# Expert weights written by indirect DMAs into a DRAM scratch instead of by masks on VectorE and GpSimd

### Which function is being tuned?

```python
x = x + xattn(layernorm(x), ctx)          # 16 heads, 77 context rows
h = layernorm(x)
q = (h @ Wq).reshape(b, t, 2, 4, 64)
sim = einsum('btphn,hkpn->pbthk', q, keys)        # 2 x 4 heads x 64 keys
sc, ix = top_k(sim, 8)                            # 8 keys of each half
all_sc = sx[..., :, None] + sy[..., None, :]      # 64 candidates of a head
all_ix = ixx[..., :, None] * 64 + ixy[..., None, :]
scores, pk = top_k(all_sc, 8)
idx = take_along_axis(all_ix, pk)                 # 4 x 8 experts of 2048; numbers past 2047 clamp
w = silu(einsum('btd,bthkd->bthk', h, down_embed[idx])) * softmax(scores)
experts = einsum('bthk,bthkd->btd', w, up_embed[idx])
out = x + silu(h @ Wg + bg) * (h @ Wu + bu) @ Wd + bd + experts
```

### What does the change do?

A dense scratch in DRAM (experts x tokens, two copies taking turns) is cleared by a DMA from a tile of zeros. Retrieval works out, for each token, 32 expert numbers and weights, adds the weights of repeated numbers, sends the repeats to spare rows, and makes 32 target addresses. GpSimd's queue then issues 32 indirect DMAs for each tile of 128 tokens, each of which writes 128 fp32 values. An expert block reads its 128x512 part of the scratch into its ring slot, so TensorE's transposes of it go. All 16 MLP blocks of a step come first, then the 16 of experts; attention of the next step is laid over blocks 1 to 17, retrieval over 18 to 31. The ring has 4 slots, the projection comes two blocks after the gate, and gate and hidden tiles have three copies. The low parts of the weight pieces, the bias rows and the normalising of the attention, which GpSimd did, are VectorE's.

```diff
-RING = 3
+RING = 4
+LAG = 2
+DEEP = LAG + 1
+ORDER = [(MLP, j) for j in range(FB)] + [(EXPERT, j) for j in range(EB)]
...
         if i == 0:
-            for k, (what, x) in enumerate(RETRIEVE):
-                at[0][k // 6][(k % 6) // 2].append((what, x, 0))
+            lay(0, RETRIEVE, 0, 0, 8)
         if i + 1 < NST:
-            todo = ATTEND + RETRIEVE
...
+            lay(i, ATTEND, i + 1, 8 if i == 0 else 1, 20 if i == 0 else 18)
+            lay(i, RETRIEVE, i + 1, 20 if i == 0 else 18, NB)
...
# SyncE's queue
+            def clear(i):
+                if i >= 2:
+                    for s in range(RING):
+                        e.wait_ge(d_dense[s], 16 * denses((i - 1) * NB - RING + s))
+                else:
+                    e.wait_ge(s_zeros, 1)
+                e.dma_start(dense_dram[i % 2][0:NEXP, :].rearrange("(m p) t -> p m t", p=P),
+                            zeros[:, :].unsqueeze(1).to_broadcast([P, EB, ST])).then_inc(d_zero[i % 2], 16)
+            def fill_dense(n):
+                if n < NB * NST and block(n)[0] == EXPERT:
+                    s, (kind, j), i = n % RING, block(n), n // NB
+                    if j == 0:
+                        e.wait_ge(d_scatter[i % 2], 16 * TT * HT * (i // 2 + 1))
...
+                    e.dma_start(f(ring[s][:, DENSE:DENSE + ST]),
+                                dense_dram[i % 2][j * P:(j + 1) * P, :]).then_inc(d_dense[s], 16)
...
-                if n:
-                    fill_second(n + RING - 1)
+                if n >= LAG:
+                    fill_second(n + RING - LAG)
+                fill_dense(n + RING - 1)
+                if m == 1 and 0 < i < NST - 1:
+                    clear(i + 1)
...
# TensorE
-                else:
-                    e.wait_ge(s_dense, i * EB + j + 1)
-                    flips(e, 5, [dense[j % 2][:, t * P:(t + 1) * P] for t in range(TT)]).then_inc(s_dense_turned, 1)
...
-                if n:
-                    project(n - 1)
+                if n >= LAG:
+                    project(n - LAG)
...
# VectorE, retrieval from part 4 on (before: one-hots, bounds and codes of all keys, and the spread below)
+                    step(e.tensor_tensor(onehot[:, :, :], ranks[:, :, :],
+                                         digits_f[:, :].unsqueeze(2).to_broadcast([P, 2 * HT, TOP]), ALU.is_equal))
...
+                    step(e.tensor_reduce(keys_of[:, :], onehot[:, :, :], AX.X, ALU.add))
...
+                if part == 6:
+                    step(e.tensor_tensor(same[:, :, :], number[:, :].unsqueeze(2).to_broadcast([P, HT, HT]),
+                                         number[:, :].unsqueeze(1).to_broadcast([P, HT, HT]), ALU.is_equal))
+                    e.wait_ge(s_ret, steps[0])
+                    step(e.tensor_tensor(shares[:, :, :], same[:, :, :],
+                                         weight[:, :].unsqueeze(1).to_broadcast([P, HT, HT]), ALU.mult))
+                    step(e.tensor_tensor(same[:, :, :], same[:, :, :], earlier[:, :, :], ALU.mult))
+                if part == 7:
                     if i >= 2:
...
+                        e.wait_ge(d_scatter[i % 2], 16 * TT * HT * (i // 2))
+                    step(e.tensor_reduce(repeats[:, :], same[:, :, :], AX.X, ALU.add))
+                    step(e.tensor_tensor(best[:, :], spare[:, :], number[:, :], ALU.subtract))
+                    step(e.tensor_reduce(summed[:, i % 2, t, :], shares[:, :, :], AX.X, ALU.add))
...
+                    e.tensor_scalar(target[:, i % 2, t, :], number[:, :], float(ST), token[:, t:t + 1],
+                                    ALU.mult, ALU.add).then_inc(s_target, 1)
...
-            def spread(i, j, q):
...
-                        e.tensor_tensor(shaped(kept[1 + (h - HALF) * 2 + j % 2]), code(h), by_first(bounds, h),
-                                        ALU.is_gt).then_inc(s_kept, 1)
...
-                    did("spread", s_spread, e.tensor_tensor(v4, shaped(kept[0]), by_first(firsts, h), ALU.mult))
...
+                else:
+                    e.wait_ge(d_dense[n % RING], 16 * denses(n))
+                    e.tensor_tensor(g[:, :], f(ring[n % RING][:, DENSE:DENSE + ST]), g[:, :], ALU.mult).then_inc(s_hidden, 1)
...
# GpSimd, after its constants: the whole of its work (before: half of the spread, pieces, bias rows, normalising)
+            for i in range(NST):
+                flat = dense_dram[i % 2].rearrange("e t -> (e t)").unsqueeze(1)
+                e.wait_ge(d_zero[i % 2], 16 * (i // 2 + 1))
+                for t in range(TT):
+                    e.wait_ge(s_target, i * TT + t + 1)
+                    for r in range(HT):
+                        e.indirect_dma_start(
+                            flat, bass.IndirectOffsetOnAxis(ap=target[:, i % 2, t, r:r + 1], axis=0),
+                            summed[:, i % 2, t, r:r + 1], None).then_inc(d_scatter[i % 2], 16)
```

More of the change, by code:

```diff
@@ L35 @@
 SLOT = SECOND + 2 * D
-FAR = -3.0e38
+DENSE = 2 * D
 HT, HC = H * TOP, H * TOP * TOP
[L38 to L46, removed]
+ORDER = [(MLP, j) for j in range(FB)] + [(EXPERT, j) for j in range(EB)]
 def block(n):
-    return (FIRST if n < NB else LATER)[n % NB]
+    return ORDER[n % NB]
 ATTEND = [("load", 0)] + [("stat", t) for t in range(TT)] + [("norm1", 0)]
@@ L64, with lay @@
 RETRIEVE.insert(2 * PARTS + 1, ("nextx", 0))
-PIECES = 5
 def places():
     at = [[[[] for _ in range(3)] for _ in range(NB)] for _ in range(NST)]
+    def lay(i, stages, tile, start, stop):
+        free = [(n, p) for n in range(start, stop) for p in range(3)]
+        for k, (what, x) in enumerate(stages):
+            n, p = free[k * len(free) // len(stages)]
+            at[i][n][p].append((what, x, tile))
     for i in range(NST):
         if i == 0:
-            for k, (what, x) in enumerate(RETRIEVE):
-                at[0][k // 6][(k % 6) // 2].append((what, x, 0))
+            lay(0, RETRIEVE, 0, 0, 8)
         if i + 1 < NST:
-            todo = ATTEND + RETRIEVE
[L77 to L85, removed]
-                else:
[L87 to L91, removed]
+            lay(i, ATTEND, i + 1, 8 if i == 0 else 1, 20 if i == 0 else 18)
+            lay(i, RETRIEVE, i + 1, 20 if i == 0 else 18, NB)
     return at
@@ L122, in program @@
         x1_dram = nc.dram_tensor("x1_scratch", (2, P, TT, D), f32).ap()
+        dense_dram = [nc.dram_tensor(f"dense_scratch{i}", (NEXP + HT, ST), f32).ap() for i in range(2)]
         ident = sb("ident", [P, P])
@@ L175, in program @@
         zn = [sb(f"zn{i}", [P, D]) for i in range(2)]
[L176 to L186, removed]
+        gate = [sb(f"gate{i}", [P, ST]) for i in range(DEEP)]
+        hidH = [sb(f"hid{i}H", [P, ST], f32r) for i in range(DEEP)]
+        hidL = [sb(f"hid{i}L", [P, ST], f32r) for i in range(DEEP)]
         stats = sb("stats", [P, 2, 6])
@@ L190, in program @@
         mx, den, rden = (sb(n, [P, NH]) for n in ("mx", "den", "rden"))
+        u32 = mybir.dt.uint32
         top = sb("top", [P, 2 * HT])
-        index = sb("index", [P, 2 * HT], mybir.dt.uint32)
+        index = sb("index", [P, 2 * HT], u32)
         index_f = sb("index_f", [P, 2 * HT], bf16)
-        cand, left, weight = (sb(n, [P, HC]) for n in ("cand", "left", "weight"))
-        best, row, beyond, counted = (sb(n, [P, HT]) for n in ("best", "row", "beyond", "counted"))
-        count = sb("count", [P, HT], bf16)
+        cand = sb("cand", [P, HC])
+        best, weight, number = (sb(n, [P, HT]) for n in ("best", "weight", "number"))
+        place = sb("place", [P, HT], u32)
+        digits = sb("digits", [P, 2 * HT], u32)
+        digits_f = sb("digits_f", [P, 2 * HT], bf16)
+        onehot = sb("onehot", [P, 2 * HT, TOP], bf16)
+        keys_of = sb("keys_of", [P, 2 * HT])
+        same = sb("same", [P, HT, HT], bf16)
+        shares = sb("shares", [P, HT, HT])
+        repeats = sb("repeats", [P, HT])
         total, inv = sb("total", [P, H]), sb("inv", [P, H])
-        onehot = sb("onehot", [P, H * TOP * NX], bf16)
+        summed = sb("summed", [P, 2, TT, HT])
+        target = sb("target", [P, 2, TT, HT], u32)
         x_v = x.rearrange("b (s t p) d -> (b s) p t d", t=TT, p=P)
@@ L246, in program @@
         d_first, d_second = [sem(f"d_first{i}") for i in range(RING)], [sem(f"d_second{i}") for i in range(RING)]
+        d_dense = [sem(f"d_dense{i}") for i in range(RING)]
         d_save = [sem(f"d_save{i}") for i in range(RING)]
@@ L262, in made_slot, with denses @@
         def made_slot(kind, j):
-            return FIRST.index((kind, j))
-        piece_of, pieces, turned_before, pool_before = {}, [], [], []
+            return ORDER.index((kind, j))
+        def denses(n):
+            return sum(block(m)[0] == EXPERT for m in range(n % RING, n + 1, RING))
+        piece_of, pieces, turned_before = {}, [], []
         for n in range(NB):
-            kind, j = FIRST[n]
+            kind, j = ORDER[n]
             piece_of[n] = len(pieces)
@@ L275, in by_tensor @@
             n, c = pieces[r]
```

(108 more changed lines are left out.)

330 lines of the change are left out of this document (74 added, 256 removed).

### What does the profiler show before the change?

How to read it: one execution, slowest core, us unless ns; L and a number is a source line. 1 busy time by engine, 2 the same in 40 slices (tenths; PEclk the granted TensorE clock), 3 DMA queues, 4 the chain that set the end, 5 groups by cost and what they waited for, 6 DMA issues and landing times.

```text
span 3267.6 us, 33539 instructions
## 1 busy us (share of the span) xinstructions
PE 2564.9 (78%) x10885; PEld 2056.0 (63%) x10885; DVE 2322.0 (71%) x4819; ACT 804.4 (25%) x1185; POOL 1187.4 (36%) x928
## 2 busy tenths in 40 slices
PE   3566778548897689876898598976898678985998
PEld 2455657436676477755776476755777467764886
DVE  3539675897758876697667967598756977678676
ACT  1223232222322232222322223221322223222111
POOL 0212444443333243424333333423433333423454
PEclk7688889879998799988999799987999889997999
DMA  4533434334354344434354353444344343442654
GB/s 148 189 135 131 169 126 168 119 120 158 105 173 142 129 135 146 151 130 177 110 174 136 109 167 111 160 142 146 123 137 165 119 148 115 163 135 92 201 188 132
DMA packets 133712, 467.56 MB, mean 143 GB/s; under 512 B 16225, under 2 KB 36745, under 8 KB 113571
## 3 DMA queue, kind: packets, MB, share of 16 engines
q1 hardware_dynamic: 133539, 465.42, 42.1%
HBM read 394.11 MB, written 70.94 MB: 142 GB/s over the span
## 4 chain that ended last, share of the span: by engine, by line
PE 48%; DVE 35%; issue 8%; ACT 4%; POOL 2%; SPq 1%; DMA 1%; DVEq 0%; POOLq 0%; ACTq 0%
PE bank L297 15%; PE bank L298 15%; PE bank L299 15%; PE bank L304 3%; DVE onehot L1052 2%; DVE kept L1092 2%; DVE kept L1087 2%; DVE gate L1211 2%; DVE gate L1214 2%; ACT hid0H L857 1%; ACT hid1H L857 1%; DVE onehot L1015 1%; DVE cand L983 1%; DVE index L971 1%; DVE dense L1109 1%
## 5 line engine op out<-in xcount | busy, mean ns | idle before, releaser
L1273 POOL TENSOR_TENSOR dense<-dense,spreadG 128x512 f32<-128x512 f32 x256 | 343.0, 1340 | 1293.3 <-DVEq L1111 1282.2
L297 PE MATMUL bank<-zT,ring 128*128 128x512 f32 x1536 | 629.1, 410 | 89.8 <-ACT gate L849 26.6
L298 PE MATMUL bank<-zT,ring 128*128 128x512 f32 x1536 | 619.5, 403 | 0.0
L299 PE MATMUL bank<-zT,ring 128*128 128x512 f32 x1536 | 619.3, 403 | 0.0
L297 PEld LDWEIGHTS bank<-zT,ring 128*128 128x128 f32 x1536 | 302.0, 197 | 168.2 <-issue 53.5
L1266 POOL TENSOR_TENSOR spreadG<-kept,firsts 128x512 f32<-128x512 bf16 x256 | 298.2, 1165 | 167.0 <-DVE kept L1087 144.3
L299 PEld LDWEIGHTS bank<-zT,ring 128*128 128x128 f32 x1536 | 300.5, 196 | 67.5
L298 PEld LDWEIGHTS bank<-zT,ring 128*128 128x128 f32 x1536 | 301.5, 196 | 62.1
L304 PE MATMUL bank<-ident,dense 128*128 128x128 f32 x512 | 95.5, 318 | 309.6 <-POOL dense L1273 246.0
L1269 POOL TENSOR_TENSOR spreadG<-spreadG,seconds 128x512 f32<-128x512 f32 x256 | 318.7, 1245 | 20.1
L304 PEld LDWEIGHTS bank<-ident,dense 128*128 128x128 f32 x512 | 70.3, 163 | 338.9 <-issue 266.8
(11 more groups left out here) (176 smaller groups left out, 4983.3 us busy)
## 6 DMA issues: line engine op xcount, KB each, us to landing
ring<-mlp_scratch SPq DMA_DIRECT2D x112, 1024.0 KB, 5.2
ring<-expert_scratch SPq DMA_DIRECT2D x224, 512.0 KB, 3.7
ring<-mlp_scratch SPq DMA_DIRECT2D x112, 512.0 KB, 3.6
narrow<-wq_scratch SPq DMA_DIRECT2D x32, 512.0 KB, 5.8
zT<-wo_scratch SPq DMA_DIRECT2D x8, 2048.0 KB, 9.3
wide<-w_scratch SPq DMA_DIRECT2D x8, 2048.0 KB, 8.3
mlp_scratch<-ring SPq DMA_DIRECT2D x16, 1024.0 KB, 5.5
expert_scratch<-ring SPq DMA_DIRECT2D x32, 512.0 KB, 3.6
```

Of the source, the lines that this page charges most:

```text
L297: e.matmul(o, lH, rH, start=first, stop=False)
L298: e.matmul(o, lH, rL, start=False, stop=False)
L299: return e.matmul(o, lL, rH, start=False, stop=final)
L1273: last = e.tensor_tensor(d4, d4, g4, ALU.add)
```

### What were the times without the change?

| | before |
|---|---|
| time, median of 3 runs | 3269.75 us (3267.93 to 3271.36) |
| the profiled execution | 3268.89 us, span 3267.6 us |
| mean granted TensorE clock | 0.887 |
| busy: TensorE | 2564.9 us (78%), 10885 matmuls |
| busy: VectorE | 2322.0 us (71%) |
| busy: GpSimd | 1187.4 us (36%) |
| busy: ScalarE | 804.4 us (25%) |
| DMA | 467.56 MB, 143 GB/s |
| chain that ended last | TensorE 48%, VectorE 35%, issue 8%, ScalarE 4%, GpSimd 2% |

### Faster or slower?

The kernel now needs 1.8% more time.

| | before | after |
|---|---|---|
| time, median of 4 runs | 3268.84 us (3266.80 to 3271.36) | 3324.76 us (3319.28 to 3335.34) |
| busy: TensorE | 2564.9 us | 2499.5 us, 10373 matmuls |
| busy: VectorE | 2322.0 us | 1413.0 us |
| mean granted TensorE clock | 0.887 | 0.868 |

The ratio is 1.0175, 95% interval 1.0148 to 1.0201: the change makes the kernel slower by 1.75%, although VectorE lost 909 us of work and TensorE 65 us.

A forecast was written before the change was run, and what follows sets the result against it. VectorE's mask work was taken to bound the step, through GpSimd. 228 us outside the steps plus 8 x 279 us of TensorE streaming, 150 us of remaining waits and about 80 us for step 0 gave 2690 us, range 2500 to 3100.

The forecast's parts named there:

- up to 1.6 us each they hide: 128 indirect DMAs a step on GpSimd's queue have all but some 78 us of a step; up to 1.6 us each costs nothing.
- the 1.5 us assumed: Time taken for each indirect DMA on GpSimd's queue, close to its 1.34 us for a pass over 128x512.
- the 2.4 us: Break-even time of each indirect DMA on GpSimd's queue.
- 80 us, for step 0: Stall by the scatters in step 0, which has little time between its retrieval and its first expert block: about 80 us.
- The strongest way to the other side: An indirect DMA on GpSimd's queue takes 3 us: step 462 us, kernel 3920 us; slower was given 0.16.
- What the masks' going brings: Spread leaves VectorE, freeing 103 us a step; TensorE loses 64 dense transposes a step and the 31 us wait for GpSimd's dense.
- about 176 us a step: VectorE's work after the change, down from 279 us in a step of 380 us.
- 279 streaming, 19 of waits: TensorE's step: 1270 matmuls at 0.22 us each, plus half of the 38 us of waits not from GpSimd's dense.
- 1270: TensorE's matmuls a step after the change, 1334 less 64 dense transposes.
- the stretch of 380 us: Taken as one steady step of the kernel before: TensorE streams for 311 us and stands for 69 us.
- 228 us: Span of the kernel outside eight steps of 380 us, kept as it was in the forecast sum.

### Why was the prediction wrong?

**The main cause.** The forecast was 2690 us and the kernel took 3324.76 us, because the 131072 four-byte writes slow the transfers beside them until the DMA engines are full, which the forecast had not priced at all, and because the scratch's rows, 2048 B apart, made the writes dearer than they need be. With one indirect DMA a step instead of 128, and all else as changed, the kernel took 2705.71 us; with all of them and rows 2304 B apart it took 2912.24 us. So of the 619 us lost, 413 us hang on the row pitch. A burst of scatters of the changed kernel and a stretch without any (span, PE busy, PEld, DVE, ACT, POOL, clock, DMA share, GB/s):

```profile
1360.00:1500.00 140.00, 100.97 (x391) 77.91 (x389) 71.58 (x207) 29.81 (x44) 107.26 (x108) 0.87 0.99 154
1620.00:1740.00 120.00, 115.28 (x513) 93.34 (x513) 44.56 (x110) 28.67 (x45) 0.00 (x0) 0.99 0.48 161
```

The engines are busy twice as long for the same rate, so they have nothing left for the fills that TensorE waits for.

**The step that failed: "up to 1.6 us each they hide".** The forecast treated an indirect DMA as a stretch of GpSimd's queue and let it hide behind the other engines if that queue kept up. There it was right: 991 ns each, 1.25 us apart in a burst, less than the 1.5 us assumed and far from the 2.4 us at which the queue would have eaten the gain. But hidden on GpSimd is not hidden on the 16 DMA engines, which also bring each block's weights. The sum had no term for them. Before, the queue of the weights took 42.1% of the span; with one indirect DMA a step it took 1528 us for its 532.54 MB, with 128 of them 2296 us for the same bytes. TensorE waited 468.5 us for late transfers and what hangs on them (0.9 us with one indirect DMA a step), and its same 10373 matmuls took 124 us longer at a mean granted clock of 0.868 instead of 0.944.

**Where it was lost.** The last additions of a step show it. In the changed kernel (count, ns, first to last start):

```profile
L1120 DVE TENSOR_TENSOR raw<-bank,raw x32: 679/691/693, 713.0 to 3320.4; 128x512 f32<-128x512 f32 x32
```

and in the same kernel with one indirect DMA a step:

```profile
L1120 DVE TENSOR_TENSOR raw<-bank,raw x32: 672/682/692, 649.7 to 2701.5; 128x512 f32<-128x512 f32 x32
```

Up to the first of them the scatters cost 63 us; the forecast had allowed 80 us, for step 0. Each of the seven steps after that takes some 372.5 us instead of 293.1 us, 556 us in all, where the forecast put the scatters at nothing.

**The strongest way to the other side had the wrong mechanism.** In it the kernel lost by a slow issue on GpSimd, 3 us for each indirect DMA. The kernel did lose, with an issue under half of that: 1024 KB weight fills took 18.4 us instead of 5.2 us, the loads for a step's last addition 35.1 us instead of 4.9 us, and VectorE waited 237.8 us for reads of the dense weights. In one step SyncE, which issues in program order, stood 43.5 us behind those additions, and TensorE then did nothing for 35.5 us. The granted clock fell in such stretches (0.60 in one where TensorE stood for more than half).

**What the masks' going brings came out right, partly by luck.** VectorE was to fall to about 176 us a step and TensorE to need 298 us (279 streaming, 19 of waits). With one indirect DMA a step, a step took 293 us. Two stretches of that kernel, in the same columns:

```profile
1300.00:1660.00 360.00, 333.86 (x1474) 271.53 (x1473) 198.57 (x469) 101.16 (x140) 0.96 (x1) 0.97 0.55 188
1660.00:2020.00 360.00, 337.43 (x1497) 273.77 (x1496) 180.17 (x437) 96.33 (x142) 0.96 (x1) 0.98 0.55 191
```

In 293 us that is 154 us of VectorE and 273 us of TensorE, about 1209 matmuls. The forecast had 1270, because the stretch of 380 us that it took for a step is longer than one. In the kernel before, the last additions run from

```profile
L1197 DVE TENSOR_TENSOR raw<-bank,raw x32: 677/679/692, 756.8 to 3264.5; 128x512 f32<-128x512 f32 x32
```

which is 358 us a step, so 402 us lay outside eight steps and not 228 us; with one indirect DMA a step it was 360 us. Eight steps too dear by 5 us each and an outside too cheap by 132 us nearly make up the gap: without the 80 us for step 0 the forecast would have been 2610 us, against 2706 us. No run takes the masks' going apart from the deeper ring, the projection two blocks later and the new order of blocks, so how much of the 564 us between the kernel before and this run each brings isn't shown.

**The clears** were not in the sum either. Cut to a sixteenth they gave back 118 us beside the scatters, and split into sixteen parts with all their bytes 174 us, so much of their cost is the lump ahead of the loads in SyncE's order and not the bytes. The smaller gain of the small clears, which remain one DMA, isn't explained by any run.

**What stays open.** The pitch moved the time from 3734.65 us (4096 B) over 3324.76 (2048 B) and 3046.16 (2112 B) to 2912.24 us (2304 B), and targets within 512 B cost 4063.56 us. That shows that where the writes land decides how much they hinder the transfers beside them. That sharing low address bits is the reason is argued and not shown: it does not give the time at 2112 B. Which part of the memory or of the DMA engines is hindered wasn't measured, nor whether the pitch acts through the writes to differing rows or through the spare rows, which take 47% of the writes. No run leaves those repeats out, though they carry nothing that is read.

### What carries over to other kernels?

Price a transfer on every resource it uses: an indirect DMA that is cheap and hidden on its issuing engine can still fill the DMA engines, and the fills that share them lose. For scattered small writes try a row pitch off the power of two, spread them over the step, and split large clears that stand ahead of loads in one queue: these three took this change from 1.0175 of the kernel before to 0.8529. Read the length of a step from a line that runs once a step.

### What did the runs show of the hardware?

- The row pitch of the target moves the cost of 4-byte scattered writes: over 120 to 140 us of a burst the DMA engines, 0.95 to 1.00 busy, brought 101 GB/s at 4096 B, 154 GB/s at 2048 B and 256 GB/s at 2304 B, with up to 17 indirect DMAs in 20 us each time. The Trainium skill, DMA: Bandwidth & Descriptors, section "Latency and other measured facts", lists a like drop for large DMA copies at row pitches of 2 MiB and over, leaves channel aliasing as an inference, and advises padding by a few KiB. Here the pitches are 2 and 4 KB, far below the sizes of that table, and padding 2048 B by 256 B took the kernel from 3324.76 to 2912.24 us; no run shows whether the cause is the same.
- Writes of a DMA that all land within 512 B, in 32 rows for the whole kernel, are the dearest: 4063.56 us against 3324.76 us for the same number.
- The busy share of the scatters' own queue stayed at 0.9 to 1.5% of the span in the runs with all of them; their cost shows as longer packets of the other queue (1528 us with one indirect DMA a step, 2296 us with 128, for the same 532.54 MB). The share of a queue doesn't tell what it costs. The Trainium skill, DMA: Bandwidth & Descriptors, section "SWDGE vs HWDGE vs iDMA", says that an engine goes round between the queues fed by GpSimd and those fed by SyncE; the longer packets here agree with sharing of that kind, but turns alone are not the whole of it: the same 32768 packets of scatters let an expert fill land after 45.4 us at 4096 B and after 8.9 us at 2304 B.
- The cost in kernel time grows faster than the count: 32768 elements cost 67 us (256 DMAs) to 107 us (1024 DMAs), 131072 cost 619 us.
